# Attention row sums: ones-matmuls per four key tiles instead of per two, with the fourth tile added on VectorE

### What is the reference?

```python
attn = jnp.einsum('gqd,gkd->gqk', q, k) * norm
attn = jax.nn.softmax(attn, axis=-1)
ctx = jnp.einsum('gqk,gkd->gqd', attn, v)
```

### Which lines change?

The eight key tiles of a pair now form two sets of four. GpSimd adds the second and third tile of a set (as many additions as before), VectorE adds the fourth in place into `acc`, one instruction of 128x1024 float32 per head, and the product with ones follows once per set. In the last pair the second half keeps its two sets of two tiles. VectorE's additions stand at step 4 (first set) and at step 0 of the next pair (second set): the first head's after the maxima `pre`, the second head's after the maxima `post`. The products move to the place after the first transposed score tile of step 6 and of step 2 of the next pair.

```diff
-    SETS = [(0, 1), (2, 3), (4, 5), (6, 7)]
-    SUMS_AT = (3, 5, 7, 9)
-    ADDED = [kt for tiles in SETS for kt in tiles[1:]]
+    SETS = [(0, 1, 2, 3), (4, 5, 6, 7)]
+    LAST_SETS = [(0, 1, 2, 3), (4, 5), (6, 7)]
+    ADDED = [kt for tiles in SETS for kt in tiles[1:3]]
     ADDS = len(ADDED)
+    VEC_ADDED = [tiles[3] for tiles in SETS]
+    VEC_ADD_AT = [(kt + 1) % QT for kt in VEC_ADDED]
+    SUMS_AT = (6, QT + 2)
...
+            def last_add(u, n, hd):
+                kt = VEC_ADDED[n]
+                eng.wait_ge(s_ex, exps_done(u, kt, CC * (hd + 1)))
+                eng.wait_ge(s_add[hd], adds_to(u, SETS[n][2]))
+                eng.tensor_tensor(acc[:, hd, :], acc[:, hd, :], probs[:, (QT * u + kt) % RING, hd, :], ALU.add)\
+                    .then_inc(s_vadd[hd], 1)
...
                     for n in range(2 * CC):
                         scores_t(u, kt, n)
+                        if n == 0 and kt == SUMS_AT[0]:
+                            sums(u, 0)
+                        if n == 0 and kt == SUMS_AT[1] - QT and u >= 1:
+                            sums(u - 1, 1)
...
+                    set_done = [(w, n) for w, n in ((u, 0), (u - 1, 1)) if kt == VEC_ADD_AT[n] and w >= 0]
+                    for w, n in set_done:
+                        last_add(w, n, 0)
...
                     for w, m in post:
                         maximum(w, m)
+                    for w, n in set_done:
+                        last_add(w, n, 1)
```

More of the change, by code:

```diff
@@ L592, in attention @@
     GROUPS = 2 * CC
-    SETS = [(0, 1), (2, 3), (4, 5), (6, 7)]
-    SUMS_AT = (3, 5, 7, 9)
-    ADDED = [kt for tiles in SETS for kt in tiles[1:]]
+    SETS = [(0, 1, 2, 3), (4, 5, 6, 7)]
+    LAST_SETS = [(0, 1, 2, 3), (4, 5), (6, 7)]
+    ADDED = [kt for tiles in SETS for kt in tiles[1:3]]
     ADDS = len(ADDED)
+    VEC_ADDED = [tiles[3] for tiles in SETS]
+    VEC_ADD_AT = [(kt + 1) % QT for kt in VEC_ADDED]
+    SUMS_AT = (6, QT + 2)
+    ALL_SUMS = len(SETS) * (PAIRS - 1) + len(LAST_SETS)
     NORM_AFTER = 6
@@ L696, in attention @@
         s_add = [sem("exps_added0"), sem("exps_added1")]
+        s_vadd = [sem("last_exps_added0"), sem("last_exps_added1")]
         s_on = sem("sums_done")
@@ L740, in adds_to, with vec_adds_to @@
             return ADDS * u + ADDED.index(max(kt, tiles[1])) + 1
+        def vec_adds_to(u, n):
+            return len(SETS) * u + n + 1
         def bank(what):
@@ L900, in _ @@
                         split_w(u + 4)
-                    if kt in ADDED and not (u == PAIRS - 1 and kt in SETS[-1]):
+                    if kt in ADDED and not (u == PAIRS - 1 and kt in LAST_SETS[-1]):
                         add(u, kt)
@@ L967, in sums @@
             def sums(u, n):
-                final = n == len(SETS) - 1
+                sets = LAST_SETS if u == PAIRS - 1 else SETS
+                final = n == len(sets) - 1
                 if n == 0:
@@ L971, in sums @@
                 if u == PAIRS - 1 and final:
-                    sources = [probs[:, (QT * u + kt) % RING] for kt in SETS[n]]
+                    sources = [probs[:, (QT * u + kt) % RING] for kt in sets[n]]
                 else:
                     for hd in range(2):
-                        eng.wait_ge(s_add[hd], adds_to(u, SETS[n][-1]))
+                        if sets[n][-1] in VEC_ADDED:
+                            eng.wait_ge(s_vadd[hd], vec_adds_to(u, n))
+                        else:
+                            eng.wait_ge(s_add[hd], adds_to(u, sets[n][-1]))
                     sources = [acc]
@@ L1012, in _ @@
                         weighted(u - 1, QT - 1)
[L1013 to L1017, removed]
+                    if u == PAIRS - 1 and kt == QT - 1:
+                        sums(u, 1)
                     for w, m in post:
@@ L1041, in _ @@
             weighted(PAIRS - 1, QT - 1)
-            for n, step in enumerate(SUMS_AT):
-                if step >= QT:
-                    sums(PAIRS - 1, n)
+            sums(PAIRS - 1, len(LAST_SETS) - 1)
             eng.wait_ge(s_pre, 3)
@@ L1081, in _ @@
                         if old >= 0 and cc == 0:
-                            eng.wait_ge(s_add[hd], adds_to(old // QT, old % QT))
+                            if old % QT in VEC_ADDED:
+                                eng.wait_ge(s_vadd[hd], vec_adds_to(old // QT, VEC_ADDED.index(old % QT)))
+                            else:
+                                eng.wait_ge(s_add[hd], adds_to(old // QT, old % QT))
                         tile = 2 * CC * kt + n
@@ L1086, in _ @@
                                        ps_t[tile % BANKS][:], ACT.Exp, scale=SCALE).then_inc(s_ex, 1)
+                        if n == 1 and kt == SUMS_AT[-1] - QT and u >= 1:
+                            copy_sums(u - 1)
                     if kt == 0 and u >= 1:
                         copy_context(u - 1)
-                    if kt == SUMS_AT[-1] - QT and u >= 1:
-                        copy_sums(u - 1)
                     if u == 0 and kt == 0:
@@ L1221, in _ @@
                             pack_maxima(w)
+                    set_done = [(w, n) for w, n in ((u, 0), (u - 1, 1)) if kt == VEC_ADD_AT[n] and w >= 0]
+                    for w, n in set_done:
+                        last_add(w, n, 0)
+                    if u == PAIRS - 1:
+                        for w, n in set_done:
+                            last_add(w, n, 1)
+                        set_done = []
                     if u == PAIRS - 1 and kt == 0:
                         fold()
-                    if kt == 4 and u >= 1:
+                    if kt == 5 and u >= 1:
                         inverse(u - 1)
@@ L1241, in _ @@
             eng.wait_ge(s_pv, QT * PAIRS)
-            eng.wait_ge(s_on, len(SETS) * PAIRS)
+            eng.wait_ge(s_on, ALL_SUMS)
             eng.wait_ge(s_cn, PAIRS - 1)
```

### Where does the old version spend its time?

The page is one execution under the profiler, slowest core; times in us unless marked ns, Lnnn a source line. Parts: engine busy times, 40 slices in busy tenths (PEclk is TensorE's granted clock), DMA queues, the critical chain, the costliest instruction groups (busy, mean ns, idle before and its releaser), DMA issues. The chain is left out here.

```text
span 1271.8 us, 17343 instructions
## 1 busy us (share of the span) xinstructions
PE 1216.0 (96%) x6120; PEld 758.5 (60%) x6120; DVE 744.0 (58%) x1371; ACT 537.8 (42%) x919; POOL 568.7 (45%) x429
## 2 busy tenths in 40 slices
PE   6997999999999999999996999989999999999897
PEld 3775555455555555554345888776566556668776
DVE  6637666666666666667756877762222132225988
ACT  3521555555555555556643554422222122222342
POOL 1132566666666666657741344462111111108770
PEclk8997999999999999999996999999999999999999
DMA  7622322333333322223315673509998789845550
GB/s 281 232 59 68 76 59 69 75 76 77 73 71 76 77 70 68 56 50 88 92 51 169 212 256 109 207 11 354 349 329 325 285 315 401 341 160 189 183 191 34
DMA packets 75837, 199.18 MB, mean 157 GB/s; under 512 B 22726, under 2 KB 31302, under 8 KB 70888
## 3 DMA queue, kind: packets, MB, share of 16 engines
q1 hardware_dynamic: 55928, 112.82, 29.1%
q0 software_dynamic: 19824, 85.26, 18.8%
HBM read 156.56 MB, written 41.16 MB: 155 GB/s over the span
## 5 line engine op out<-in xcount | busy, mean ns | idle before, releaser
L883 POOL TENSOR_TENSOR acc<-probs 128x1024 f32<-128x1024 f32 x126 | 298.5, 2389 | 186.8 <-PE ps_o L980 186.0
L1127 DVE TENSOR_REDUCE mx<-ps_s 128x1 f32<-128x512 f32 x496 | 308.7, 684 | 94.7 <-PE ps_s L930 93.2
L1085 ACT ACTIVATE probs<-ps_t 128x512 f32<-128x512 f32 x512 | 271.3, 599 | 153.2 <-PE ps_t L950 136.4
L930 PE MATMUL ps_s<-stack 96*128 96x512 f32 x496 | 207.3, 432 | 6.4 <-DVE part L1118 5.1
L950 PE MATMUL ps_t<-stack 98*128 98x512 f32 x512 | 208.0, 417 | 3.9 <-ACT probs L1085 3.0
L930 PEld LDWEIGHTS ps_s<-stack 96*128 96x128 f32 x496 | 92.8, 192 | 94.2 <-DVE mx L1127 52.4
L950 PEld LDWEIGHTS ps_t<-stack 98*128 98x128 f32 x512 | 96.9, 191 | 71.5 <-ACT probs L1085 41.6
L961 PE MATMUL ps_o<-probs,v_all 128*32 128x512 f32 x1024 | 136.4, 605 | 0.0
L2205 DVE TENSOR_TENSOR gu<-sil,ps_up 128x512 f32<-128x512 f32 x44 | 30.2, 685 | 129.2 <-PE ps_up L1718 109.1
L1594 POOL DMA_INDIRECT xe_d<-h,slot_i x64 | 72.0, 1125 | 60.4 <-DVE slot_i L2041 43.0
L1912 ACT ACTIVATE gu_h<-gu 128x512 fp32r<-128x512 f32 x44 | 27.8, 631 | 150.8 <-DVE gu L2205 150.8
(11 more groups left out here) (294 smaller groups left out, 1964.3 us busy)
## 6 DMA issues: line engine op xcount, KB each, us to landing
e_gu<-in_wgu POOLq DMA_DIRECT2D x15, 2816.0 KB, 10.5
ws_raw<-in_wsh SPq DMA_DIRECT2D x35, 768.0 KB, 5.8
stack<-part SPq DMA_DIRECT2D x176, 128.0 KB, 2.3
e_da<-in_wd_a POOLq DMA_DIRECT2D x16, 1024.0 KB, 6.8
e_db<-in_wd_b POOLq DMA_DIRECT2D x16, 384.0 KB, 8.4
x_sb<-in_x SPq DMA_DIRECT2D x16, 256.0 KB, 4.4
wm<-in_wmod SPq DMA_DIRECT2D x4, 1024.0 KB, 6.8
xe_d<-zero SPq DMA_DIRECT2D x16, 256.0 KB, 9.2
```

The costliest lines, as they stand in the source:

```text
L883: eng.tensor_tensor(acc[:, hd, :], old, new, ALU.add).then_inc(s_add[hd], 1)
L930: eng.matmul(bank(what), stack[u % SLOTS3][0:STACK, hd, qt * P:(qt + 1) * P], stack[u % SLOTS3][0:STACK, 2 + hd, cc * HALF:(cc + 1) * HALF ...
L1085: eng.activation(probs[:, (QT * u + kt) % RING, hd, cc * HALF:(cc + 1) * HALF], ps_t[tile % BANKS][:], ACT.Exp, scale=SCALE).then_inc(s_ex, 1)
L1127: eng.tensor_reduce(mx[:, u % 2, at, cc:cc + 1], bank(("S", u, m)), AX.X, ALU.max)\
```

### What were the times without the change?

| what | value |
|---|---|
| median of three runs | 1267.03 us (1264.28 to 1269.23) |
| the profiled execution's own time / its span | 1273.57 us / 1271.8 us |
| TensorE matmul busy over the span | 1216.0 us (96%) |
| VectorE busy over the span | 744.0 us (58%) |
| ScalarE / GpSimd busy over the span | 537.8 us (42%) / 568.7 us (45%) |
| TensorE busy, 190 to 610 us, in stretches of 60 us | 59.86 to 60.00 us each |
| VectorE busy in the same stretches | 37.02 to 41.20 us each |
| granted TensorE clock in them | 1.00 |

### What was predicted before the run?

The prediction took TensorE's order of work to bound the attention, with VectorE just as full at a pair's start; -27 + 6 + 30 = +9 us, less a little for overlapping waits, gave 1275 us, 1252 to 1292 for 8 cases in 10.

### Did it help?

The kernel now needs 4.8% more time.

The changed kernel takes 1328.7 us (median of four runs, 1321.16 to 1334.87) against 1267.79 us before: a ratio of 1.0477 with a 95% interval of 1.0449 to 1.0505. It is slower by about 61 us. The profiled execution has a span of 1328.7 us, against 1271.8 us before.

The account below looks back on a forecast made before the run.

Parts of the forecast that it names:

- VectorE is full at a pair's start and two additions there delay a score tile by 2.0 us: Step 0, among six maxima: the last score tile of step 1 starts at about 301.3 instead of 299.30 us.
- 30 us is all these additions cost: VectorE's two additions of step 0: a delay of 2.0 us, 15 times, adds 30 us.
- GpSimd's work is the same in amount and so has no price: GpSimd's additions in the attention: the amount of work stays the same; no term in the sum.
- an addition takes 1.17 us: VectorE's four additions a pair: 1024 columns take about 1.17 us each, from 1756 ns for 1536 columns.
- the additions of step 4 fall into a wait for the projection: VectorE's two additions of step 4: they fall into a wait for a projection; no term in the sum.
- fewer products would be worth 27 us: TensorE in the attention: 31 blocks of products with ones removed at 0.88 us each, 27 us saved.
- 6 us for their new places: Blocks left between score tiles: extra switches at 0.2 us a block add 6 us over 31 blocks.
- 1246: Other side: step 0 additions delay no score tile, -27 + 6 = -21 us; chance of faster by over 0.5%: 0.22.

### Why the kernel became slower and the prediction fell short

The main cause of the measured outcome: the two additions that VectorE got at the start of every pair of heads (step 0) push back the row maxima that free TensorE's three score banks, TensorE pauses for them, and in part of the pairs the clock granted to it then falls. With these two additions left out alone, the kernel took 1272.3 us instead of 1328.7, against 1268.3 before.

The attention part, from the first row maxima to the output projection, can be laid out over the runs. It took 550.0 us before and 609.2 us after. Making GpSimd wait for the small VectorE subtraction that follows the row maxima (128x16) brought it to 596.2 us (-13.1). Leaving out the additions of step 0 as well brought it to 545.9 us (-50.2). Leaving out VectorE's other two additions, in the middle of the pair (step 4), too brought it to 538.7 us (-7.2). The rest, 11.3 us below the kernel before, is what the fewer products in their new places are worth. Together: 13.1 + 50.2 + 7.2 - 11.3 = 59.2 us. The shares depend on the order: with the subtraction still blocked, leaving out the additions of step 0 took the part from 609.2 to 552.5 us (-56.8), and freeing the subtraction then gave 6.5 us more.

Point by point, the forecast being 1275 us:

- **That VectorE is full at a pair's start and two additions there delay a score tile by 2.0 us: right.** With the subtraction unblocked, a pair at full clock took 35.46 us with these additions and 33.36 us without, 2.10 us apart.
- **That 30 us is all these additions cost: the step that failed.** They cost 50.2 us. The forecast priced TensorE's pauses as time alone and left the granted clock at 1.00, where it stood throughout the pairs before from 124 us on. In the trace after, a block of eight products with the values goes from 1.06 to 1.94 us right behind the second pause of a pair's start, and pairs with a mean granted clock of 0.91 and 0.87 took 39.35 and 40.72 us against 36.50 us at 1.00. With the subtraction freed, the twelve full pairs behind the first took 437.8 us with these additions and 400.4 us without. Of these 37.4 us some 25 us are pauses (12 x 2.1) and some 12 us the slower clock. The remaining 12.8 us lie almost wholly in the last three pairs, where the two were not separated. The Trainium skill (TensorE: Matmul & The Clock Gate, section "Part 1: The HAM clock gate (the "warmup" mystery)") says that the clock is set by how busy TensorE has been of late. That in the changed kernel the clock fell in or right behind the second pause of a full pair, and in none of the twelve full pairs without these additions, agrees with that. A shorter halt did not lower it: with the additions of step 0 left out, pairs with a blocked subtraction had TensorE idle for 0.5 us (34.30 less 33.77) and kept 1.00, while a full-clock pair with the additions has 1.9 us (35.46 less 33.59). Why only some pairs fall, and whether halts as long from another cause would do the same in these pairs, was not tried.
- **That GpSimd's work is the same in amount and so has no price: wrong.** It is the same in amount, but it moved onto VectorE's small subtraction, which then took 2.40 instead of 0.17 us. Putting the subtraction first saved 13.1 us, about 1.0 us in a pair at full clock.
- **That an addition takes 1.17 us: right when undisturbed** (1.21 us), but 1.51 us in the mean; the longest, in the last pair, took 4.53 us beside one GpSimd addition and the normalising multiplication on GpSimd.
- **That the additions of step 4 fall into a wait for the projection: right in the pairs that have one,** where leaving them out changed nothing (33.36 and 33.38 us). The last three pairs have no projection ahead of them. There the additions cost 7 to 8 us, part of it clock; in the changed kernel's last pair the product with ones waits 5.74 us for an addition that stands behind VectorE's folding of the projection's weights:

```profile
701.43 1.94 PE L992 MATMUL ps_o<-acc,ones_col 128*32 128x512 f32 x8 [5.74 <-DVE acc L1164]
```

- **That fewer products would be worth 27 us, less 6 us for their new places, 21 us in all: too much.** Without any addition on VectorE, and with the subtraction freed, the attention gained 11.3 us and the kernel ended at 1257.05 us, not 1246. A middle pair gained 34.48 - 33.38 = 1.10 us, where 2 x 0.88 - 2 x 0.2 = 1.36 us was reckoned, and the last stretch lost 4.3 us (44.74 against 40.40). TensorE waits 5.5 us for exponentials there, against 2.7 us before. What holds those exponentials was not isolated.

### What carries over to other kernels?

An engine that is idle on average can still be full in the very stretch where work is put: lay the new instructions into the order of that stretch, and count the banks that they hold up. Where the busiest engine runs at full clock without a break, expect that a new pause of it can cost more than its length: here about a third of what one placement cost in the full pairs (12 of 37 us) was lost clock. When work moves to VectorE or GpSimd changes its times, look at every small VectorE instruction with two SBUF inputs that now meets a long GpSimd instruction: it can last as long as that one.

### What did the runs show of the hardware that was not expected?

- A VectorE subtraction of 128x16 took 2.40 us when it started 0.01 us behind a GpSimd addition of 2.38 us, and 0.18 us when GpSimd started behind it. Row maxima beside the same additions kept their 680 ns.
- Two TensorE pauses of 0.9 and 1.0 us some 2 us apart were followed by the 1.2 GHz level in some pairs and not in others (five of twelve full pairs of the changed kernel). Pairs that were 1.0 us longer for the blocked subtraction alone, with TensorE idle for 0.5 us, kept 2.4 GHz.
